# Hough and Haar block on eight cores: reciprocals of the vote totals on transposed blocks, votes rounded by ScalarE, tiles rounded by GpSimd

**Profiler page.** How to read it: one execution, slowest core, us unless ns; L and a number is a source line. 1 busy time by engine, 2 the same in 40 slices (tenths; PEclk the granted TensorE clock), 3 DMA queues, 4 the chain that set the end, 5 groups by cost and what they waited for, 6 DMA issues and landing times.

```text
span 126.6 us, 2634 instructions; the slowest of 8 cores (125.6 to 126.6 us)
## 1 busy us (share of the span) xinstructions
PE 101.5 (80%) x1095; PEld 70.3 (56%) x1095; DVE 72.9 (58%) x144; ACT 50.7 (40%) x94; POOL 20.7 (16%) x51
## 2 busy tenths in 40 slices
PE   6659998630599999799979999999977788897700
PEld 4212497610194999586335999857733336684500
DVE  0024669999457495454449980199047997322480
ACT  0040473000223710434829940295032997732600
POOL 7500001400000000000940000000100000491282
PEclk9999999999559999999999999999999999999995
DMA  3899999999999302999996009910000000000004
GB/s 43 204 292 293 312 298 332 351 321 333 335 337 325 114 12 49 254 302 317 330 333 251 0 5 273 322 72 0 5 5 0 0 0 0 0 0 0 5 8 171
DMA packets 6511, 20.90 MB, mean 165 GB/s; under 512 B 1112, under 2 KB 1504, under 8 KB 6240
## 3 DMA queue, kind: packets, MB, share of 16 engines
q1 hardware_dynamic: 5920, 17.45, 44.2%
q0 software_dynamic: 432, 3.12, 7.5%
q10 hardware_dynamic: 144, 0.13, 0.3%
HBM read 20.17 MB, written 0.52 MB: 163 GB/s over the span
## 4 chain that ended last, share of the span: by engine, by line
PE 49%; DVE 18%; DMA 10%; ACT 8%; issue 6%; SPq 4%; POOL 2%; POOLq 0%; DVEq 0%
PE psum L621 15%; PE psum L694 10%; DMA raw<-votec 10%; PE psum L609 9%; DVE rtot L1118 7%; PE psum L558 4%; ACT devs L976 3%; PE psum L536 2%; PE psum L760 2%; SPq L419 2%; ACT bands L1004 2%; DVE ht L1127 1%; PE psum L527 1%; DVE zst L1138 1%; PE psum L775 1%
## 5 line engine op out<-in xcount | busy, mean ns | idle before, releaser
L609 PE MATMUL psum<-ht,w_rho_r 128*128 128x360 f32 (+1 forms) x72 | 15.4, 366 | 1.7 <-ACT ht L854 1.7
L609 PEld LDWEIGHTS psum<-ht,w_rho_r 128*128 128x128 f32 x72 | 13.4, 211 | 5.1 <-ACT ht L854 4.2
L558 PE MATMUL psum<-ring,rT 128*128 128x160 f32 (+7 forms) x96 | 12.3, 281 | 1.6 <-DVE ring L1096 1.6
L694 PE MATMUL psum<-tiles,zT 128*128 128x288 f32 (+9 forms) x84 | 13.0, 314 | 0.0
L694 PEld LDWEIGHTS psum<-tiles,zT 128*128 128x128 f32 x84 | 12.0, 189 | 1.5 <-issue 0.8
L536 PE MATMUL psum<-rT 128*128 128x512 f32 x37 | 11.5, 425 | 1.5 <-DVE X L1255 1.4
L558 PEld LDWEIGHTS psum<-ring,rT 128*128 128x128 f32 x96 | 11.4, 191 | 1.9 <-issue 1.8
L895 ACT ACTIVATE z<-psum,vec 128x360 f32<-128x360 f32 x8 | 4.5, 563 | 16.0 <-DVE zst L1138 16.0
L527 PE MATMUL psum<-X,wto 128*32 128x512 f32 x32 | 8.5, 597 | 2.3 <-DMA X<-x 2.3
L621 PE MATMUL psum<-pad,w 32*32 32x512 f32 x288 | 10.3, 598 | 0.0
L1255 DVE SCALAR_TENSOR_TENSOR X<-psum,vec,X 128x1024 f32<-128x1024 f32 x8 | 9.8, 1279 | 0.6 <-PE psum L744 0.6
(11 more groups left out here) (162 smaller groups left out, 146.7 us busy)
## 6 DMA issues: line engine op xcount, KB each, us to landing
X<-x SPq DMA_DIRECT2D x8, 512.0 KB, 11.8
early_piece<-rest SPq DMA_DIRECT2D x4, 512.0 KB, 17.3
piece_raw<-rest SPq DMA_DIRECT2D x4, 512.0 KB, 8.2
piece_votes<-rest SPq DMA_DIRECT2D x4, 512.0 KB, 14.0
piece_z<-rest SPq DMA_DIRECT2D x3, 512.0 KB, 7.2
tiles<-votet POOLq DMA_DIRECT2D x1, 1084.0 KB, 14.0
tiles<-votet POOLq DMA_DIRECT2D x1, 1082.0 KB, 18.7
tiles<-votet POOLq DMA_DIRECT2D x1, 880.0 KB, 10.6
```

The costliest lines, as they stand in the source:

```text
L558: mm = nc.tensor.matmul(bank[HOUGH_BANKS[c]][:, a * NA:b * NA], rT[:, l, k, g, :], votes_of(ring, c, k), start=(k == 0 and l == 0), stop=( ...
L609: mm = nc.tensor.matmul(o[:, :, c0:c0 + CSEG + pads], w_rho_r[:, wl, s, :], ht4[:, hl, b, :, CZ - CSEG - pads:CZ], start=(first and s == 0 ...
L694: return nc.tensor.matmul(bank[NR * g + r][:, :].rearrange("p (y x) -> p y x", x=WW)[:, y0:y1, x0:x1], zT[:, g, c, l, w, :, :].rearrange(" ...
```

**Starting point.**

- time, median of 3 runs: 129.92 us (129.83 to 131.27)
- profiled execution: time; span of the slowest core: 128.41 us; 126.6 us
- busy: TensorE, VectorE, ScalarE, GpSimd: 101.5, 72.9, 50.7, 20.7 us
- clamp of a total, L1117, 128x480: 3 of 649 ns
- reciprocal of a total, L1118, 128x480: 3 of 3153 ns, 9.5 us busy
- products with the votes, L558, both groups: 96, 12.3 us busy

**Computes.**

```python
y     = conv1x1(x, W_to, b_to)                              # 8 images, 128 -> 32 channels, 32x32
total = jnp.maximum(vote.sum(axis=0), 1.0)                  # one total per column of vote
ht    = einsum('bcp,pq->bcq', relu(y), vote) / total        # Hough transform: 1024 pixels -> rho x theta
z     = conv(ht, W_filt) + b_filt                           # 9 taps along rho
z     = relu(batchnorm(z, gamma_f, beta_f))
iht   = einsum('bcq,pq->bcp', z, vote) / 32                 # back projection, same vote matrix
h2    = conv3x3(concat([y, iht]), W_cat) + b_cat
v     = batchnorm(x + conv1x1(h2, W_from, b_from))
# then a Haar wavelet block on each image: fusion, spatial and channel gates, projection, inverse, + v
```

**Patch.**

- `total_of`: instead of clamp and reciprocal on 480 columns, the totals (equal in all partitions) are transposed in blocks of 32x32, one column of each block is clamped and inverted (15 columns), and a second transpose of that column, broadcast, writes all 480 columns back.
- The totals are summed from the unrounded votes, half by half, ahead of the products; chunks 1 and 2 sum in banks 6 and 7 instead of 4 and 5.
- ScalarE rounds all six halves, after its first two `rT` copies.
- `tiles` is loaded on SyncE's queue, ahead of the pieces, as plain F32, and GpSimd rounds it in place.
- In group 1 ScalarE and VectorE do the copies of the spread ahead of the z outputs and statistics.

```diff
-HOUGH_BANKS, TOTAL_BANKS, SPREAD_BANKS = (0, 1, 2), (3, 4, 5), (4, 5, 6, 7)
+HOUGH_BANKS, TOTAL_BANKS, SPREAD_BANKS = (0, 1, 2), (3, 6, 7), (4, 5, 6, 7)
...
+        tiles_in = at("tiles_in", [128, NTILE], F32, r_tiles)
         tiles = at("tiles", [128, NTILE], F32R, r_tiles)
+        tot_t = at("tot_t", [128, CROWS // 32, 32], F32, r_q + 4 * B * ZSEG)
+        rec = new("rec", [128, NCH, CROWS // 32])
...
             sp.dma_start(wfrom[:, :], ins["wfrom_t"]).then_inc(sem("wfrom_in"), 16)
+            for c in range(NCH):
+                sp.dma_start(tiles_in[:, TCH[c]:TCH[c + 1]], ins["votet"][:, TCH[c]:TCH[c + 1]]) \
+                    .then_inc(sem(f"tiles_in{c}"), 16)
...
-            pool.wait_ge(sem(f"votes_in{NCH - 1}_1"), 16)
             for c in range(NCH):
-                pool.dma_start(tiles[:, TCH[c]:TCH[c + 1]], ins["votet"][:, TCH[c]:TCH[c + 1]]) \
-                    .then_inc(sem(f"tiles_in{c}"), 16)
+                pool.wait_ge(sem(f"tiles_in{c}"), 16)
+                pool.tensor_copy(tiles[:, TCH[c]:TCH[c + 1]], tiles_in[:, TCH[c]:TCH[c + 1]]).then_inc(sem("tiles_r"), 1)
...
-            def vote_totals(c):
-                if c == 0:
-                    pe.wait_ge(sem("ones_half_ok"), 1)
-                else:
-                    pe.wait_ge(sem("y_sb"), c)
-                for k in range(KP):
+            def vote_totals(c, half):
+                pe.wait_ge(sem(f"votes_in{c}_{half}"), 16)
+                for k in range(KH * half, KH * half + KH):
                     a, b = KEPT[c][k]
                     mm = nc.tensor.matmul(bank[TOTAL_BANKS[c]][:, a * NA:b * NA], ones_half[:, :],
-                                          votes_of(ring, c, k).bitcast(BF16)[:, 1::2], start=(k == 0), stop=(k == KP - 1),
+                                          votes_of(raw, c, k).bitcast(BF16)[:, 1::2], start=(k == 0), stop=(k == KP - 1),
                                           skip_group_check=True)
...
+            pe.wait_ge(sem("ones_half_ok"), 1)
             for c in range(NCH):
-                hough(0, c, 0)
-                vote_totals(c)
+                if c == 1:
+                    pe.wait_ge(sem("rT_lo"), 2)
+                for half in range(2):
+                    vote_totals(c, half)
+                    hough(0, c, 0, range(KH * half, KH * half + KH))
                 hough(0, c, 1)
-            warm_ones(WARM_SPREAD, RT_BANKS[1])
+            pe.wait_ge(sem("ht_norm"), 1)
+            warm_ones(WARM_SPREAD, TOTAL_BANKS[0])
             spread(0)
...
# ScalarE
-            round_votes(*ROUND_ACT[0])
             rT_hi(0)
             rT_hi(1)
-            round_votes(*ROUND_ACT[1])
+            for c in range(NCH):
+                round_votes(c, 0)
+                round_votes(c, 1)
             y_to_pad(0)
             y_to_pad(1)
-            round_votes(*ROUND_ACT[2])
...
             z_out(2)
+            ht4_hi(4)
+            ht4_hi(5)
             z_out(3)
-            ht4_hi(J)
-            for b in range(J + 1, B):
-                ht4_hi(b)
-                z_out(b - 1)
-            z_out(B - 1)
+            ht4_hi(6)
+            ht4_hi(7)
+            for b in range(J, B):
+                z_out(b)
...
# VectorE
             def total_of(c):
                 dve.wait_ge(sem("total_ps"), c + 1)
-                link(V.tensor_scalar(rtot[:, c, :], bank[TOTAL_BANKS[c]][:, 0:CROWS], 1.0, None, ALU.max))
-                link(V.reciprocal(rtot[:, c, :], rtot[:, c, :]))
+                link(V.transpose(tot_t[:, :, :].rearrange("p b n -> p (b n)"), bank[TOTAL_BANKS[c]][:, 0:CROWS]))
+                link(V.tensor_scalar(rec[:, c, :], tot_t[:, :, 0], 1.0, None, ALU.max))
+                link(V.reciprocal(rec[:, c, :], rec[:, c, :]))
+                link(V.transpose(rtot[:, c, :], rec[:, c, :].unsqueeze(2).to_broadcast([128, CROWS // 32, 32])))
...
-            round_votes(*ROUND_DVE[0])
             rT_lo(0)
             rT_lo(1)
-            round_votes(*ROUND_DVE[1])
-            total_of(0)
-            round_votes(*ROUND_DVE[2])
-            ht_norm(0, 0)
-            for c in range(1, NCH):
+            for c in range(NCH):
                 total_of(c)
                 ht_norm(0, c)
...
+            ht4_lo(4)
+            ht4_lo(5)
             z_stats(3)
-            ht4_lo(J)
-            ht4_lo(J + 1)
+            ht4_lo(6)
+            ht4_lo(7)
             for b in range(J, B):
                 z_stats(b)
-                if b + 2 < B:
-                    ht4_lo(b + 2)
```

More of the change, by code:

```diff
@@ L163 @@
 ACT_FIRST = 2
-ROUND_ACT = ((0, 0), (1, 0), (2, 0))
-ROUND_DVE = ((0, 1), (1, 1), (2, 1))
 assert NPIECE == len(SLOTS)
@@ L341, in votes_of @@
             return buf[:, KOFF[c][k]:KOFF[c][k] + (b - a) * NA]
[L343 to L347, removed]
         def flag_of(engine):
@@ L438, in _ @@
             sp.dma_start(w2t[:, :], ins["w2_t"]).then_inc(sem("l1_in"), 16)
-            sp.wait_ge(sem("votes_r_act"), len(ROUND_ACT))
-            sp.wait_ge(sem("votes_r_dve"), len(ROUND_DVE))
+            sp.wait_ge(sem("votes_r"), 2 * NCH)
+            sp.wait_ge(sem("total_ps"), NCH)
             sp.wait_ge(sem("looked"), NCH)
@@ L547, in transposes_r, with hough @@
                         mm.then_inc(sem("rT_ps"), 1)
-            def hough(g, c, l):
-                for k in range(KP):
+            def hough(g, c, l, ks=range(KP)):
+                for k in ks:
                     if l == 0 and k % KH == 0:
@@ L553, in hough @@
                         if g == 0:
-                            wait_rounded(pe, c, k // KH)
+                            pe.wait_ge(sem("votes_r"), 2 * c + 1 + k // KH)
                     if l == 1 and k % KH == 0:
@@ L562, in hough @@
                     mm.then_inc(sem("hough_ps"), 1)
-            def vote_totals(c):
-                if c == 0:
-                    pe.wait_ge(sem("ones_half_ok"), 1)
-                else:
-                    pe.wait_ge(sem("y_sb"), c)
-                for k in range(KP):
+            def vote_totals(c, half):
+                pe.wait_ge(sem(f"votes_in{c}_{half}"), 16)
+                for k in range(KH * half, KH * half + KH):
                     a, b = KEPT[c][k]
                     mm = nc.tensor.matmul(bank[TOTAL_BANKS[c]][:, a * NA:b * NA], ones_half[:, :],
-                                          votes_of(ring, c, k).bitcast(BF16)[:, 1::2], start=(k == 0), stop=(k == KP - 1),
+                                          votes_of(raw, c, k).bitcast(BF16)[:, 1::2], start=(k == 0), stop=(k == KP - 1),
                                           skip_group_check=True)
-                mm.then_inc(sem("total_ps"), 1)
+                if half:
+                    mm.then_inc(sem("total_ps"), 1)
             def spread(g):
                 pe.wait_ge(sem("ht_norm"), NCH * (g + 1))
[L580 to L583, removed]
+                pe.wait_ge(sem("y_sb"), 2 * g + 2)
                 for j in range(J):
@@ L682, in back @@
                 if g == 0:
-                    pe.wait_ge(sem(f"tiles_in{c}"), 16)
+                    pe.wait_ge(sem("tiles_r"), c + 1)
                 if c == 0:
@@ L909, in round_votes @@
                 act.wait_ge(sem(f"votes_in{c}_{half}"), 16)
-                copy(half_of(ring, c, half), half_of(raw, c, half)).then_inc(sem("votes_r_act"), 1)
-            round_votes(*ROUND_ACT[0])
+                copy(half_of(ring, c, half), half_of(raw, c, half)).then_inc(sem("votes_r"), 1)
             rT_hi(0)
             rT_hi(1)
-            round_votes(*ROUND_ACT[1])
+            for c in range(NCH):
+                round_votes(c, 0)
+                round_votes(c, 1)
             y_to_pad(0)
             y_to_pad(1)
-            round_votes(*ROUND_ACT[2])
             act.wait_ge(sem("w_rho_in"), 16)
@@ L1085, in look @@
             def look(c):
-                dve.wait_ge(sem("votes_r_act"), c + 1)
-                dve.wait_ge(sem("votes_r_dve"), c + 1)
+                dve.wait_ge(sem("votes_r"), 2 * c + 2)
+                dve.wait_ge(sem("total_ps"), c + 1)
                 low = raw[:, CHOFF[c]:CHOFF[c + 1]].bitcast(U16)[:, ::2]
@@ L1092, in look @@
                                        accum_out=rest[:, c:c + 1]).then_inc(sem("looked"), 1)
-            def round_votes(c, half):
-                dve.wait_ge(sem(f"votes_in{c}_{half}"), 16)
-                V.tensor_copy(half_of(ring, c, half), half_of(raw, c, half)).then_inc(sem("votes_r_dve"), 1)
             def relu_y(i):
```

**Predicted.** The prediction took VectorE, with three serial totals ahead of the spread, to bound the kernel where the change acts. Its sum: 129.9 - 6.0 - 2.0 - 0.5 + 0.3 = 121.7 us, range 118.8 to 124.8.

**Effect.** The kernel now needs 8.5% less time.

The changed kernel took 118.64 us (median of 4 runs, 118.02 to 121.06) against 129.88 us before in the same comparison: a ratio of 0.915 with a 95% interval of 0.906 to 0.923. That is faster by 11.2 us; the forecast was 121.7 us, with a range of 118.8 to 124.8 us, so the gain was larger than the range allowed, by 0.2 us. In some executions the cores of one die run at a lower granted clock and the time is longer; the medians include these, the ratios leave them out.

The account below looks back on a forecast made before the run.

Parts of the forecast that it names:

- The spread's start: On the path through the three vote totals: the spread starts near 26.5 us instead of 32.55, 6.0 us saved.
- The new limit: Ahead of the spread: TensorE behind ScalarE's roundings, products and most totals done about 25.7 us, then the last multiply.
- The clock: Behind the spread: without a long idle stretch TensorE's clock stays up; 1.3 us on 18 products, 2 us in all.
- The order in group 1: In the second group: ScalarE's new order of work gives perhaps 0.5 us, as TensorE is already nearly full there.
- GpSimd's interference: Where GpSimd rounds the tiles: its interference with VectorE loses 0.3 us.
- the rival of roundings of over 8 us each: At the tiles: GpSimd's three roundings hold up VectorE and the back projection waits, 130.5 us; chance of slower 0.02.

**Why the prediction named the right cause and too small a gain.**

The main cause of the 11.2 us is the reciprocal of the vote totals. VectorE used to invert 480 columns three times in series, 3.16 us each, while TensorE waited for the spread; it now clamps and inverts 15 columns in 0.18 and 0.25 us between two transposes of 0.68 us. With the wide reciprocals put back alone, the changed kernel took 127.4 us instead of 118.6 us; with the short ones put alone into the old kernel, it went from 129.4 us to 123.0 us.

**The spread's start** (the spread is the step that waits for all three totals). The forecast was 6.0 us earlier. Measured as the mean of the cores: 6.05 us. That the two agree is luck: the forecast went from 32.55 us, the latest core of before, to 26.5 us, while the means went from 31.47 to 25.42 us, so start and end were both about 1.1 us too late. Between the profiled, slowest cores it was 6.8 us (32.55 to 25.76 us). On its own the short total brought 5.0 us of it (spread at 26.5 instead of 31.5 us); the totals from unrounded votes with all roundings on ScalarE brought the other 1.1 us, and only together with the short total, since with the wide reciprocals put back the spread was at 31.3 us again.

**The new limit.** The forecast said that TensorE, behind ScalarE's roundings, would be the new limit: its products and sums of votes done near 25.7 us, and behind them only the last multiply. Half of this held. TensorE's products start at 17.0 us, when ScalarE's first rounding is done, and from then on TensorE paces the totals: its sums were ready at 17.98, 20.51 and 23.08 us, and VectorE took up each total 0.03 to 0.04 us later, on all eight cores alike. VectorE was nearly as slow: a total with its multiply came every 2.48 to 2.49 us where TensorE did not hold it (the short totals alone in the old kernel) and every 2.54 and 2.57 us here, so the two engines run in step. By these rates a faster TensorE alone would gain next to nothing, and a faster VectorE alone only what it saves on one total; no run tests this. What the forecast had wrong is both ends of the path. TensorE's products were done by 24.4 us and not 25.7, as it did them and the remaining sums in 7.4 us without a gap where the forecast allowed 8.6 us. And behind TensorE's last sum stands not one multiply but a whole total with its multiply, 2.6 us on VectorE, from 23.1 to 25.7 us. The two errors are of opposite sign, and that the sum came out nearly right is luck.

**The clock.** The forecast gave 2 us back from the granted clock behind the spread, because no long idle stretch would be left. It was 2.5 us: the spread with two rho convolutions took 4.67 us instead of 7.17 us. Part of the shortfall is that the forecast was read off one core, where this stage had taken 6.86 us. It had also counted on a gain in the projections behind this stage; they took 1.85 us before and after. In the old kernel with 10 more matmuls on ones in the idle stretch, and nothing else changed, seven of eight cores did that stage in 4.7 us, which shows that it is the clock and not the rest of the work. Before, TensorE idled from 26.4 to 32.5 us, and on the profiled core the clock was granted at half, 1.2 GHz, from between 31.0 and 31.5 us on; on the other seven it fell earlier in this stretch. The Trainium skill ("TensorE: Matmul & The Clock Gate", "What's actually happening") has the clock gate follow how busy TensorE was, and the trace agrees: the clock fell on all eight cores in 6.1 us of idle time, and on none behind the 0.45 us of the changed kernel. What the forecast did not see is that the short totals alone would not have secured this: they left 1.6 to 2.2 us without work ahead of the spread, and seven of eight cores still fell to 1.2 GHz 0.7 to 2.0 us into the stage, which took 6.0 us. The votes' new order cut that gap to 0.45 us and saved 1.3 of the 2.5 us.

**The order in group 1** (the second four images; ScalarE and VectorE now copy the spread before they write z outputs and statistics). The forecast gave 0.5 us, since TensorE looked nearly full there. It was 1.24 us, and 1.4 us of time when that order alone was put back. The busy share misled: the chain of waits already left TensorE twice there, for statistics (0.6 us), a z output (0.56 us) and a copy of the spread (0.37 us) ahead of a rho convolution, once for one such round and once for two. TensorE itself stood idle for only 0.83, 0.15 and 0.25 us in this stretch of before, and for 0.51 us after. So 0.7 us of the 1.24 us shows as idle time that went; the rest does not.

**GpSimd's interference.** The forecast took 0.3 us off the gain. No such loss lies on the chain. GpSimd's three roundings (1760, 2168 and 2164 columns) took 1.65, 1.99 and 2.07 us on the profiled core, ended by 41.6 us on every core, and the back projection needed the tiles at 58.8 us; the rival of roundings of over 8 us each, with 130.5 us, did not come. They do hold up VectorE: a look of 785 uint16 columns (VectorE's search of the votes for non-zeros) took 1.07 us on every core with the roundings left to the DMA, and 1.07 to 2.23 us in the changed kernel, longer by 0.3 to 1.2 us where it ran 0.4 to 1.3 us beside a rounding, so it made next to no headway in that time. It goes the other way too: GpSimd's third rounding, 2.00 us where no look ran beside it, took up to 2.63 us where it began during one. None of this moved the end: from the projections to the 3x3 convolution each of the eight cores took 19.0 to 19.1 us, with a held-up look or without. The Trainium skill ("GPSIMD Engine Reference", "Specifications") has GpSimd share its SBUF interfaces with VectorE, with contention for VectorE instructions with two SBUF inputs; this look has two, and the durations agree.

**The step that failed** is the size of the small terms, all put on the low side: the clock by 0.5 us (2.0 forecast, 2.5 measured), the order in group 1 by 0.7 us (0.5 forecast, 1.24 measured), the interference by 0.3 us (0.3 lost forecast, none measured on the chain), and 0.2 us at the end of the span that no run explains. They raise the forecast's 8.2 us to the 10.0 us of the traces. The path to the spread was wrong as well, as told above, but its errors cancelled and took nothing from the sum. The last 1.2 us is between traces and medians: the baseline of that comparison, 129.9 us, was higher than in two later ones, 129.4 and 129.1 us, and the interval of the ratio reaches from 10.0 to 12.2 us of gain. The range reached only to 11.1 us of gain, and the miss of 0.2 us is smaller than the differences between these baselines; the terms, not the last 0.2 us, are what went wrong.

**What to carry to other kernels.**

A value that is equal in all partitions need not be inverted in every column: two block transposes around a narrow reciprocal cost 1.9 us here with clamp and waits, where clamp and wide reciprocal cost 3.8 us. When a serial chain on one engine keeps TensorE waiting, add the stage behind the wait to the price, as the clock may fall there; here it still fell on most cores behind a wait cut to 1.6 to 2.2 us. When a chain is shortened, name the engine that feeds it and add what still stands behind that engine's last step: here a whole total of 2.6 us, not one multiply. For an order change in a stage where an engine looks full, follow the chain of waits rather than read the busy share.

**What the runs showed of the hardware.**

- VectorE's reciprocal cost 3153 ns on 480 columns and 252 ns on 15, so 6.2 ns for each further column by the difference; the clamp of 480 columns cost 649 ns. The Trainium skill ("VectorE: DVE Perf Modes", "Walkthrough: the 8-slice pipeline in each mode") describes it as an iterative divide, repeated eight times; that it is by far the slowest of these operations per column agrees.
- A transpose in blocks of 32x32 of 480 f32 columns took 682 ns from PSUM and 679 ns from a broadcast column in SBUF, about as much as the multiply of 480 columns, 657 ns.
- The length of the idle time alone did not tell whether the granted clock fell. With the short totals alone in the old kernel, TensorE idled 1.6 to 2.2 us ahead of the spread: the clock fell on seven cores, one of them with 1.56 us of idle time, and stayed full on one with 2.20 us. With 10 added matmuls in the old kernel, seven cores idled 1.8 us, and it fell behind this on one of them. With 0.45 us it fell on none of eight. What decides in between is not shown.
- A VectorE look with two inputs in SBUF and a GpSimd rounding held each other up almost for as long as they overlapped: the look took 2.23 us instead of 1.07 us at 1.29 us of overlap with a rounding that had begun first, and a rounding took 2.63 us instead of 2.00 us at 0.82 us of overlap with a look that had begun first. VectorE's subtractions with one input in PSUM took 1.29 us for two beside a rounding and 1.29 us without one.
- GpSimd's rounding of f32 in place took 1.99 us for 2168 columns, 0.92 ns a column.
